# The first tile's weight products: low halves of the weights last, shorter warm-up, and every engine's order written anew

## The chip, the cores and the metric

The kernel runs on the 8 cores of one Trainium2 chip. The cores don't exchange data: core `c` works on batch element `c // 2` and stores every second token of it. The metric is the device time of the slowest core, in microseconds (us).

## What is computed

Two transformer blocks over an input of 4 batches, 512 tokens, 512 features (cut from the reference):

```python
x = x + attn_a(layernorm(x), w_qkv, b_qkv, w_dense, b_dense)   # 32 query heads, 8 key/value heads of 16, causal
x = x + ffn(layernorm(x), W_base, b_base, A_w, B_w, router_w, cores)
x = x + attn_b(layernorm(x), Wq, Wk, Wv, Wo)
x = x + ffn(layernorm(x), W_base, b_base, A_w, B_w, router_w, cores)

def ffn(x, ...):                       # a linear layer, and a low-rank mixture of 8 experts beside it
    result = x @ W_base.T + b_base
    probs = softmax(x @ router_w.T)
    mixed = einsum(per_expert(x @ A_w.T, cores), probs)
    return result + (mixed @ B_w.T) * 2
```

## The kernel before

A core computes block 1 for all 512 tokens of its batch element (four tiles of 128 tokens, numbers 0 to 3) and block 2 for its own 256 tokens (tiles 4 and 5, with keys and values of all four). All weights stay on chip.

Products are made nearly in float32: a matrix is split into a high part, rounded to the format `fp32r`, and a low part, the rest. A product is then three: high by high, high by low, low by high. For the first weight matrix, `w1`, ScalarE makes the high part (`chunk_high`, L707, from `stage` or `probs`, where the transfer lands) and VectorE the low part (`chunk_low`, L1362). `w1` comes in four chunks of 384 KB: chunks 0 and 1 are the two row halves of its left column half, chunks 2 and 3 those of its right half. All four transfers are issued at the start of SyncE's queue.

A tile of block 1 passes these steps. In brackets is the letter of each in the order strings:

- `st1` (a), `ap1` (b): statistics, and the normalised rows `xn`
- `xT` (c): four 128x128 transposes (L896) into a bank of `work`, split into `xT_hi`, `xT_lo`
- `QKV` (d), one for each half `hf` of the columns: 12 products of 384 columns (L914 high by high, L916 high by low weights, L920 low by high). VectorE drains them (L1167, L1170) and multiplies by the cosines (L1173), GpSimd by the sines (L580), `add` (e, L1182) joins the two, `split` (f) splits, `QT` (g) turns queries and keys: ten transposes for a `QT` step of block 1
- `nat` (h): scores with queries in rows (L968), from which VectorE takes the row maxima (L1231, L1227); `MT` (i) turns the maxima
- `S` (j, L998, exponential on ScalarE L769), `PV` (k, L1017), `ctx` (l), `cT` (n), `O` (o)
- `st2`, `ap2`, `fT` (p, q, r), `F24`, `mix`, `uT`, `F`, `L` (s, t, u, v, J): the second normalisation and the ffn. `lora` (w, L1044) is one product prepared for it.

Block 2 has `xP`, `KV`, `KT2` (C, D, G) for its keys. `W` (H) and `H` (I) load and round the later weights.

Each engine runs its steps in exactly the order of its string in `ORDER`; nothing is reordered at run time. Semaphores alone tie the engines together. `work` has four banks, given out in the order of TensorE's string.

`keep_warm` issues products of zeros whose result nobody reads. They stand in four places: 15 (`WARM_START`) before the first transposes, 7 (`WARM_SECOND`) before the first product, 5 (`WARM_CHUNK`) inside the first product before its second chunk, and 2 (`WARM_SCORES`) before each `nat` step of tile 0.

## Time and profile before

| | |
|---|---|
| median of 3 runs | 225.42 us (224.88 to 226.46) |
| profiled execution | 226.66 us, its slowest core's span 224.5 us |
| spans of the 8 cores | 221.3 to 224.5 us |
| TensorE busy in the span | 94% |
| VectorE, ScalarE, GpSimd busy | 73%, 63%, 39% |

The profiled execution's time is that of its slowest core's span and 2.16 us that lie around it. Busy times are from that one execution, on the slowest core if nothing else is said; busy TensorE includes the products of zeros.

### The profile page before, as it was taken

The numbers are of one execution on the slowest core, as the hardware profiler recorded it, in microseconds if no ns is written. First come the engines' busy times: TensorE is split into PE (matmuls) and PEld (weight loads), VectorE is DVE, ScalarE is ACT, GpSimd is POOL, SyncE is SP. The second block draws the span as 40 slices with busy tenths as digits, with TensorE's granted clock in tenths as the row PEclk, the third lists the DMA queues.
The fourth block names the chain that finished last, engine by engine and source line by source line (L and its number), as shares of the span: only waits on it lengthen the run. The fifth ranks groups of instructions, "written<-read, shape, count | busy, mean of one in ns | idle before, by whom it ended". The sixth has DMA issues, their size and how long they took to land.

```text
span 224.5 us, 4057 instructions; the slowest of 8 cores (221.3 to 224.5 us)
## 1 busy us (share of the span) xinstructions
PE 211.9 (94%) x1331; PEld 150.1 (67%) x1331; DVE 163.8 (73%) x486; ACT 140.5 (63%) x299; POOL 86.7 (39%) x135
## 2 busy tenths in 40 slices
PE   6879999999999999999999999989999999999873
PEld 5657968768465856648586658986786665555861
DVE  1466787888999999899676626767869999542652
ACT  2542584889882976759657782656578686695120
POOL 3833293332581130924647543494230042003030
PEclk9996999999999999999999999999999999999998
DMA  5999500300040000120023120000000000000011
GB/s 113 207 270 154 184 1 1 99 7 0 9 140 25 1 3 1 43 81 19 3 73 93 50 93 0 1 3 0 3 25 3 0 4 0 26 3 0 0 47 47
DMA packets 7539, 10.30 MB, mean 46 GB/s; under 512 B 2176, under 2 KB 4304, under 8 KB 7520
## 3 DMA queue, kind: packets, MB, share of 16 engines
q1 hardware_dynamic: 7520, 10.06, 16.3%
q8 instruction: 10, 0.16, 0.3%
q14 instruction: 9, 0.07, 0.1%
HBM read 8.91 MB, written 0.52 MB: 42 GB/s over the span
## 4 chain that ended last, share of the span: by engine, by line
PE 74%; DVE 8%; ACT 4%; DMA 4%; issue 4%; POOL 3%; SPq 2%; ACTq 0%; DVEq 0%; POOLq 0%
PE scores L998 14%; PE ctx_ps L1017 12%; PE work L968 11%; PE work L914 8%; PE work L920 7%; PE work L916 7%; PE work L896 5%; PE scores L1003 5%; DMA probs<-in_w 4%; DVE rowmax L1231 2%; POOL rstd L557 1%; PE scores L1024 1%; POOL x_sb L566 1%; PE work L1098 1%; ACT KT L745 1%
## 5 line engine op out<-in xcount | busy, mean ns | idle before, releaser
L769 ACT ACTIVATE probs<-scores 128x512 f32<-128x512 f32 (+1 forms) x128 | 66.5, 570 | 20.8 <-PE scores L998 12.0
L998 PE MATMUL scores<-QT,KT 128*128 128x512 f32 (+1 forms) x128 | 48.4, 430 | 0.0
L968 PE MATMUL work<-KT,QT 128*128 128x384 f32 (+11 forms) x144 | 43.0, 381 | 0.6 <-ACT KT L745 0.4
L1227 DVE CUSTOM_DVE_ANT_0 work<-work,seen_sb 128x288 f32<-128x288 f32 (+7 forms) x64 | 34.6, 604 | 0.3 <-PE work L968 0.3
L968 PEld LDWEIGHTS work<-KT,QT 128*128 128x128 f32 x144 | 25.4, 190 | 12.4 <-issue 5.0
L998 PEld LDWEIGHTS scores<-QT,KT 128*128 128x128 f32 x128 | 23.4, 190 | 11.8 <-ACT probs L769 5.5
L1017 PE MATMUL ctx_ps<-probs,V 128*32 128x512 f32 (+1 forms) x256 | 30.3, 574 | 0.0
L580 POOL TENSOR_TENSOR rot<-qk,sin_sb 128x160 f32<-128x160 f32 (+1 forms) x24 | 14.3, 613 | 33.1 <-DVE qk L1170 23.6
L1231 DVE TENSOR_REDUCE rowmax<-work 128x2 f32<-128x128 f32 (+7 forms) x48 | 19.9, 463 | 5.0 <-PE work L977 4.8
L914 PE MATMUL work<-w_hi,xT_hi 128*128 128x384 f32 (+1 forms) x64 | 20.6, 338 | 2.6 <-DVE w_lo L1362 2.4
L557 POOL TENSOR_TENSOR rstd<-veps,neghalf 128x1 f32<-128x1 f32 x14 | 8.6, 611 | 33.9 <-DVE veps L1146 27.1
L588 POOL TENSOR_TENSOR cT_lo<-ctx_turned,cT_hi 128x256 fp32r<-128x256 f32 x11 | 8.1, 736 | 33.2 <-ACT cT_hi L696 33.2
L916 PE MATMUL work<-w_lo,xT_hi 128*128 128x384 f32 (+1 forms) x64 | 19.0, 312 | 0.0
L1227 DVE CUSTOM_DVE_ANT_0 work<-work,seen_own_sb 128x320 f32<-128x320 f32 (+3 forms) x32 | 17.8, 626 | 0.1
L616 POOL TENSOR_TENSOR wd_lo<-stage,wd_hi 128x256 fp32r<-128x256 f32 x16 | 12.1, 789 | 14.6 <-ACT wd_hi L707 14.6
L914 PEld LDWEIGHTS work<-w_hi,xT_hi 128*128 128x128 f32 x64 | 12.1, 190 | 6.2 <-DVE w_lo L1362 2.2
L660 ACT ACTIVATE QT<-work 128x512 fp32r<-128x512 f32 x24 | 13.0, 595 | 3.8 <-PE work L896 3.7
L1227 DVE DVE_READ_ACCUMULATOR2_ANT rowmax<- 128x1 f32 x96 | 13.7, 142 | 0.0
L669 ACT ACTIVATE xn<-x_sb,offset,rstd 128x512 f32<-128x512 f32 x12 | 9.8, 817 | 6.0 <-DVE offset L1152 6.0
L914 PE MATMUL work<-wf_hi,fT_hi 128*128 128x268 f32 x48 | 12.6, 293 | 0.8 <-ACT fT_hi L696 0.8
L1017 PEld LDWEIGHTS ctx_ps<-probs,V 128*32 128x32 f32 x256 | 6.0, 108 | 10.5 <-issue 5.9
L920 PE MATMUL work<-w_hi,xT_lo 128*128 128x384 f32 (+1 forms) x64 | 12.8, 324 | 0.0
(132 smaller groups left out, 445.1 us busy)
## 6 DMA issues: line engine op xcount, KB each, us to landing
stage<-in_w SPq DMA_DIRECT2D x6, 384.0 KB, 3.1
stage<-in_wd SPq DMA_DIRECT2D x4, 512.0 KB, 5.5
stage<-in_wf SPq DMA_DIRECT2D x2, 536.0 KB, 3.9
x_sb<-in_x SPq DMA_DIRECT2D x4, 256.0 KB, 5.4
probs<-in_w SPq DMA_DIRECT2D x2, 384.0 KB, 8.6
x_own<-x_sb SPq DMA_DIRECT2D x4, 128.0 KB, 2.6
b_sb<-in_b SPq DMA_DIRECT2D x2, 192.0 KB, 8.6
QT<-minus_max SPq DMA_DIRECT2D x24, 4.0 KB
```

What stands on the lines that cost most here:

```text
L580: ins = nc.gpsimd.tensor_tensor(dst[:, :, e, :], src[:, :, 1 - e, :], tab[:, e, :].unsqueeze(1).to_broadcast([P, heads, HALF]), ALU.mult)
L616: ins = nc.gpsimd.tensor_tensor(lo[:, k, cut], src[:, k, cut], hi[:, k, cut], ALU.subtract)
L660: nc.scalar.activation(dst, src, ACT.Copy, scale=scale).then_inc(work_drained[BANK_OF[unit]], 1)
L769: nc.scalar.activation(probs[:, s % RING, lo:hi], scores[:, s % SCORE_BANKS, lo:hi], ACT.Exp).then_inc(exp_done, 1)
L914: nc.tensor.matmul(dst, turned[0][:, k, columns], weights[0][:, k, first:first + width], start=(opens and k == pieces[0]), stop=False)
L916: nc.tensor.matmul(dst, turned[0][:, k, columns], weights[1][:, k, first:first + width], start=False, stop=False)
L920: ins = nc.tensor.matmul(dst, turned[1][:, k, columns], weights[0][:, k, first:first + width], start=False, stop=(closes and k == pieces[-1]))
L968: ins = nc.tensor.matmul(bank(unit)[:, 0:len(gs) * keys], QT[:, n % QRING, q, j * P:(j + 1) * P], KT[:, layer, gs[0]:gs[-1] + 1, 0:keys], ...
L998: ins = nc.tensor.matmul(scores[:, s % SCORE_BANKS, lo:hi], KT[:, layer, g, i * P:(i + 1) * P], QT[:, n % QRING, g // 2, lo:hi], start=Tru ...
L1017: ins = nc.tensor.matmul(ctx_ps[VW * c:VW * (c + 1), lo:hi], V[:, layer, i, GH * hf + c, :], probs[:, (s + c) % RING, lo:hi], start=(i == ...
L1227: drained(nc.vector.tensor_tensor_reduce(bank(unit)[:, 0:keys], bank(unit)[:, 0:keys], seen[:, BANK - keys:BANK], 1.0, MASKED, ALU.add, AL ...
L1231: drained(nc.vector.tensor_reduce(maxima(hf)[:, e:e + len(gs), gs[0] % GH // 2, j], bank(unit)[:, 0:len(gs) * keys].rearrange("p (g k) -> ...
```

## The change

1. The two products of tile 0 (`QKV` 0, 0 and 0, 1) get a function of their own, `first_qkv`. It waits for each chunk's high part alone (`chunk_hi`), makes high by high and low by high of that chunk, and does all four products with the low parts of the weights last, with the wait for VectorE's low part (`wait_split`) only there.
2. `WARM_START`, `WARM_SECOND`, `WARM_CHUNK` go from 15, 7, 5 to 11, 5, 4: 7 products of zeros fewer.
3. All five order strings are new.

```diff
-WARM_START, WARM_SECOND, WARM_CHUNK, WARM_SCORES = 15, 7, 5, 2
+WARM_START, WARM_SECOND, WARM_CHUNK, WARM_SCORES = 11, 5, 4, 2
...
 ORDER = {
     "tensor": spelled("tensor",
-        "cddcwdgdghhhhghihhhchjdjihjhdjhcjgjikhjhjgjjhdgjhkjhjhijjjhhkkhjjhjjhjjhoojijhhkkhjjhjjhjgjjhdjhkhjjhjihjhkkhj"
+        "cdcdddgwhhhghhihhghcjhdjijhcjhdgjhkhijhjhjgjjhdhijkjhjjjhjhkkhhjgjhjjhoohjikhjhjhjhjjhkhjjhdjgjjkjhjihjhjkkhj"
...
                 for k in pieces:
-                    if unit in FIRST_PRODUCTS and k % 2 == 0:
-                        if unit == FIRST_PRODUCTS[0] and k:
-                            keep_warm(WARM_CHUNK, *zeros)
-                        wait_split(pe, 2 * unit[2] + k // 2)
                     nc.tensor.matmul(dst, turned[0][:, k, columns], weights[0][:, k, first:first + width],
...
+            def first_qkv(hf):
+                unit, x, first = ("QKV", 0, hf), tile_columns(0), hf * W_HALF
+                dst, cut = bank(unit)[:, 0:W_HALF], slice(first, first + W_HALF)
+                open_unit(unit)
+                wait_turned(("xT", 0))
+                for half in (0, 1):
+                    if (hf, half) == (0, 1):
+                        keep_warm(WARM_CHUNK, *zeros)
+                    pe.wait_ge(chunk_hi, 2 * hf + half + 1)
+                    pieces = (2 * half, 2 * half + 1)
+                    for k in pieces:
+                        nc.tensor.matmul(dst, xT_hi[:, k, x], w_hi[:, k, cut], start=(k == 0), stop=False)
+                    wait_low(("xT", 0))
+                    for k in pieces:
+                        nc.tensor.matmul(dst, xT_lo[:, k, x], w_hi[:, k, cut], start=False, stop=False)
+                for k in range(KT_HID):
+                    if k % 2 == 0:
+                        wait_split(pe, 2 * hf + k // 2)
+                    ins = nc.tensor.matmul(dst, xT_hi[:, k, x], w_lo[:, k, cut], start=False, stop=(k == KT_HID - 1))
+                close_unit(ins, unit)
```

The first place is TensorE at the second product of tile 0 (`QKV` 0, 1), the one that needs chunks 2 and 3. Before, with the two steps behind it:

```order
L914 MATMUL work<-w_hi,xT_hi 128x384 [waits w1_split]
L916 MATMUL work<-w_lo,xT_hi 128x384
L914 MATMUL work<-w_hi,xT_hi 128x384
L916 MATMUL work<-w_lo,xT_hi 128x384
L920 MATMUL work<-w_hi,xT_lo 128x384 x4
L896 MATMUL work<-ident_sb,xn 128x128 [waits xn_ready0]
L896 MATMUL work<-ident_sb,xn 128x128 x3
L1044 MATMUL ctx_ps<-probs 128x512 [waits lora_loaded]
```

The same place after, from the transposes of tile 1 on:

```order
L894 MATMUL work<-ident_sb,xn 128x128 [waits xn_ready0]
L894 MATMUL work<-ident_sb,xn 128x128 x3
L934 MATMUL work<-w_hi,xT_hi 128x384 [waits chunk_hi]
L934 MATMUL work<-w_hi,xT_hi 128x384
L937 MATMUL work<-w_hi,xT_lo 128x384 x2
L941 MATMUL work<-w_lo,xT_hi 128x384 [waits w1_split]
L941 MATMUL work<-w_lo,xT_hi 128x384
L941 MATMUL work<-w_lo,xT_hi 128x384 [waits w1_split]
L941 MATMUL work<-w_lo,xT_hi 128x384
```

The transposes of tile 1 (L896, now L894) moved ahead of this product, and `lora` (L1044) to behind the tile's first `QT`; the low parts of the weights (L916, now L941) are last, each pair behind its own wait.

The second place is ScalarE between the normalisation of tile 0 and the transposes of tile 1. Before:

```order
L707 ACTIVATE w_hi<-stage 128x2x384 [waits chunk_loaded1]
L707 ACTIVATE w_hi<-probs 128x2x384 [waits chunk_loaded2]
L707 ACTIVATE w_hi<-probs 128x2x384 [waits chunk_loaded3]
L669 ACTIVATE xn<-x_sb,offset,rstd 128x512 [waits offset_ready0]
L696 ACTIVATE xT_hi<-work 128x4x128 [waits work_filled3]
```

After:

```order
L707 ACTIVATE w_hi<-stage 128x2x384 [waits chunk_loaded1]
L669 ACTIVATE xn<-x_sb,offset,rstd 128x512 [waits offset_ready0]
L707 ACTIVATE w_hi<-probs 128x2x384 [waits chunk_loaded2]
L707 ACTIVATE w_hi<-probs 128x2x384 [waits chunk_loaded3]
L696 ACTIVATE xT_hi<-work 128x4x128 [waits work_filled2]
```

The normalisation of tile 1 (`xn`, L669) moved ahead of the rounding of chunks 2 and 3.

The third place is TensorE at the end of the program, around the last transposes of `xn` (`fT` of tile 5). Before:

```order
L920 MATMUL work<-wf_hi,fT_lo 128x268 x4
L1098 MATMUL work<-lora_sb,uT 128x268 [waits work_drained3]
L1106 MATMUL work<-lora_sb,uT 128x244
L896 MATMUL work<-ident_sb,xn 128x128 [waits xn_right,xn_ready1]
L896 MATMUL work<-ident_sb,xn 128x128 x3
```

After:

```order
L914 MATMUL work<-wf_hi,fT_lo 128x268 x4
L894 MATMUL work<-ident_sb,u 128x128 [waits work_drained2,u_ready]
L894 MATMUL work<-ident_sb,xn 128x128 [waits xn_right,xn_ready1]
L894 MATMUL work<-ident_sb,xn 128x128 x3
L1116 MATMUL work<-lora_sb,uT 128x268 [waits work_drained2]
L1124 MATMUL work<-lora_sb,uT 128x244
```

The transpose of `u` for tile 4 (`uT`) now stands directly ahead of those of `xn` for tile 5, with a wait for VectorE's `mix`. `fT` and `F24` of tile 4, which stood between the last `S` steps, moved behind the last `PV`.

## Rows read from the trace of the kernel before

**Rows 1.** The page, busy time of each engine on the slowest core.

```profile
PE 211.9 (94%) x1331; PEld 150.1 (67%) x1331; DVE 163.8 (73%) x486; ACT 140.5 (63%) x299; POOL 86.7 (39%) x135
```

**Rows 2.** The page, chain that ended last, shares of the span by engine.

```profile
PE 74%; DVE 8%; ACT 4%; DMA 4%; issue 4%; POOL 3%; SPq 2%; ACTq 0%; DVEq 0%; POOLq 0%
```

**Rows 3.** Spans of cores and mean granted clock of TensorE.

```profile
core 0: 221.6 us, clock 0.998
...
core 3: 224.4 us, clock 0.992
...
core 6: 224.5 us, clock 0.988
```

**Rows 4.** The chain in order of time, slowest core: start, duration, what.

```profile
6.32 8.76 DMA probs<-in_w
15.10 0.85 ACT w_hi L707
15.98 0.97 DVE w_lo L1362
```

**Rows 5.** Timeline of the slowest core, core 6: start, duration, engine, line [idle before].

```profile
14.07 0.84 ACT L707 ACTIVATE w_hi<-probs 128x768 fp32r<-128x768 f32 x1 [3.51 <-DMA probs<-in_w]
...
15.96 0.44 PE L914 MATMUL work<-w_hi,xT_hi 128*128 128x384 f32 x1 [1.49 <-DVE w_lo L1362]
...
17.98 1.48 PE L920 MATMUL work<-w_hi,xT_lo 128*128 128x384 f32 x4
...
28.09 0.49 PE L968 MATMUL work<-KT,QT 128*128 128x64 f32 x2
```

**Rows 6.** Timeline of core 0, from the rounding of chunk 3 on.

```profile
13.69 0.84 ACT L707 ACTIVATE w_hi<-probs 128x768 fp32r<-128x768 f32 x1 [0.18 <-DMA probs<-in_w]
...
16.39 0.87 PE L920 MATMUL work<-w_hi,xT_lo 128*128 128x384 f32 x4
...
17.63 1.12 PE L1044 MATMUL ctx_ps<-probs 16*128 16x512 f32 x2
...
20.20 0.87 PE L920 MATMUL work<-w_hi,xT_lo 128*128 128x384 f32 x4
...
24.08 0.80 PE L896 MATMUL work<-ident_r,qslot 128*128 128x128 f32 x8
...
25.14 0.49 PE L968 MATMUL work<-KT,QT 128*128 128x64 f32 x2
...
25.71 0.36 DVE L1231 TENSOR_REDUCE rowmax<-work 128x2 f32<-128x64 f32 x2 [0.22 <-PE work L977]
```

**Rows 7.** Timelines of core 2 and core 3, TensorE as chunk 2 is ready.

```profile
15.21 0.44 PE L914 MATMUL work<-w_hi,xT_hi 128*128 128x384 f32 x1 [1.44 <-DVE w_lo L1362]
...
15.62 0.44 PE L914 MATMUL work<-w_hi,xT_hi 128*128 128x384 f32 x1 [1.52 <-DVE w_lo L1362]
```

**Rows 8.** Windows of core 6 early: busy time by engine, granted clock (PEclk), DMA.

```profile
18.00:20.00 2.00, 2.00 (x9) 1.82 (x7) 0.43 (x2) 0.00 (x0) 0.85 (x2) 0.50 1.00 200
```

**Rows 9.** Windows of core 6 later: PE, PEld, DVE, ACT, POOL busy, clock.

```profile
60.00:70.00 10.00, 10.00 (x56) 6.45 (x55) 9.79 (x35) 7.03 (x14) 5.71 (x8) 1.00 0.32 97
...
150.00:160.00 10.00, 8.57 (x58) 6.33 (x58) 8.59 (x23) 5.32 (x12) 4.75 (x8) 1.00 0.00 0
```

**Rows 10.** Timeline of core 6, the end.

```profile
201.06 0.37 PE L914 MATMUL work<-wf_hi,fT_hi 128*128 128x268 f32 x1
...
202.63 0.39 PE L998 MATMUL scores<-QT,KT 128*128 128x512 f32 x1
...
207.30 0.72 DVE L1238 STREAM_TRANSPOSE ctxT<-ctx_ps 128x512 f32<-128x512 f32 x1
...
212.84 0.15 DVE L1285 TENSOR_SCALAR veps<-mv 128x1 f32<-128x1 f32 x1
...
214.56 0.66 PE L896 MATMUL work<-ident_sb,xn 128*128 128x128 f32 x4 [0.71 <-ACT xn L669]
...
215.88 0.69 DVE L1352 TENSOR_TENSOR fT_lo<-work,fT_hi 128x512 fp32r<-128x512 f32 x1 [1.49 <-ACT fT_hi L696]
```

More of the change, by code:

```diff
@@ L850, in _ @@
             uses_seen, turned_seen = [0] * WORK_BANKS, [0]
-            FIRST_PRODUCTS = [("QKV", 0, 0), ("QKV", 0, 1)]
             def open_unit(unit, needs=()):
@@ L927, in tile_columns @@
                 return slice(n % 2 * P, (n % 2 + 1) * P)
+            def first_qkv(hf):
[18 more added lines that the diff above has]
+                close_unit(ins, unit)
             def qkv(n, hf):
+                if n == 0:
+                    first_qkv(hf)
+                    return
                 x, w = (xT_hi, xT_lo), (w_hi, w_lo)
```

19 lines of the change are left out of this document (10 added, 9 removed).

## The prediction

> **What bounds the kernel now.** I read the busy times first: TensorE is busy 94% of the span and the next engine, VectorE, 73% [rows 1]. The chain that ended last is TensorE for 74% [rows 2]. So the end moves if TensorE's stream of work starts earlier, gets shorter, or loses its gaps. Then I looked at the cores one by one, because the time is that of the slowest: spans differ by 3 us although all cores run the same program [rows 3].
>
> Two things in the first 22 us explain the difference. First, the chain there goes through the transfer of the weight chunks into `probs`, then ScalarE's rounding of chunk 3, then VectorE's low part of it [rows 4]. I call t the time at which the rounding of chunk 3 starts: 13.69 on core 0 [rows 6], 15.10 on core 6 [rows 4]. On core 0 the span less t is 207.9 us. On core 6 it is 209.4, 1.5 more. That is the second thing: core 6 ran its stretch 18 to 20 us at a granted clock of 0.50, which is 1.2 of 2.4 GHz [rows 8], so that four L920 products that take 0.87 on core 0 took 1.48 [rows 5, 6], and its first `nat` product started at t + 12.99 against t + 11.45 [rows 5, 6]. What TensorE did before: it had stood idle for 1.49 us on core 6 and 1.52 on core 3, waiting for chunk 2's low part. Core 2, with 1.44 idle, kept its clock [rows 5, 7]. The two cores whose clock fell are the two slowest [rows 3].
>
> **Low parts last, and the order at the start.** Times are relative to t, with durations of core 0. Before: the second product ends at 16.39 + 0.87 = t + 3.57, then come the transposes of tile 1, `lora`, `QKV` 1, 0 (ends 20.20 + 0.87 = t + 7.38), `QT` 0, 0, `QKV` 1, 1, `QT` 0, 1 (starts at 24.08 = t + 10.39) and the first `nat` at t + 11.45 [rows 6].
>
> After: rounding of chunk 3 takes 0.84, so TensorE can take its four high products at t + 0.9. At a pace of 0.87 less some 0.2 of drain for four, 0.18 each [rows 6], they are issued by t + 1.6, and the low products of chunk 2 by t + 2.0. The low part of chunk 3 is there at 0.88 + 0.97 from the rounding's start, t + 1.85 [rows 4], so the product ends at about t + 2.4. Twelve products at 0.18 are 2.1, so `QKV` 1, 0 ends at t + 4.5 and `QKV` 1, 1 at t + 6.6. Ten transposes of `QT` 0, 0 take 0.8, `lora` 1.12 [rows 6] and two products of zeros follow: t + 8.8. The queries and keys just turned must also be drained by ScalarE. I allow 0.4 beyond that (an estimate, between 0 and 1.1) and put the first `nat` at t + 9.2, which is 2.25 earlier. But `QT` 0, 1 (0.8) is then still to be done, which leaves 1.45 of TensorE's work ahead. VectorE, counted the same way, gets to its first row maximum 2.3 earlier but owes one `add` of 0.5. **Term: -1.5 us**, bounds -2.3 (the owed steps go where the engine idles) and 0 (rival A).
>
> The rest of this stage costs nothing. ScalarE does the normalisation of tile 1 (about 0.8) ahead of chunk 2, but on core 6 it had been idle for 3.51 before that chunk landed [rows 5], and that idle time is the cover. On a core where chunk 2 lands more than 1 us sooner (core 0: t is 1.4 smaller) the cover is thin and t may move by up to 0.3, but such a core isn't the slowest. VectorE gets the drain of `QKV` 0, 0 ahead of chunk 2's low part: behind it wait chunk 2's and 3's low parts, which TensorE needs only at t + 1.6, so it hides in the same idle time. The transfers are issued as before, and nothing moves t on a late core.
>
> **Fewer products of zeros.** Seven fewer. Those in front of the transposes let `xT` start up to 1 us earlier, but everything up to chunk 2's landing at 14.07 [rows 5] waits for that transfer anyway: 0 on the path. What they can cost is the clock. After the change TensorE has finished product one by some 12.6 us on a core like core 6 (my sum of the same pieces) and then has only four transposes to do until chunk 2's high part at 14.07 + 0.84 + 0.05 = 14.96. Before, it was idle 1.49 there; now it is idle about 1.0 + 0.8 around the transposes. I expect the late cores to lose their clock as before, at the same price, 1.5: **term 0**, bounds -1.5 (kept) and +3.6 (rival B).
>
> **The end.** `fT` (0.4) and `F24` of tile 4 (201.06 to 202.63, 1.57) leave the stretch of `S` and `PV` [rows 10], which shortens TensorE's work before the last `PV` by 1.9. They go behind it, where TensorE waited. ScalarE's exponentials in that stretch are nearly as long as TensorE's work, so I count 1.6 of the 1.9. Against it stands the longer chain behind: before, `fT` of tile 5 starts 7.26 after `ctxT` (214.56 against 207.30), with `veps` at 5.54 [rows 10]. Now VectorE has `fT_lo` of tile 4 (0.69, as that of tile 5 [rows 10]) and the router's three smaller instructions (0.7 together, an estimate from that row by their sizes) in front of its steps, and `mix` (0.5, estimated likewise) ahead of `uT`, part of them in time in which it waited, behind which `fT` of tile 5 is queued on TensorE: about +1.0. **Term: -0.6**, bounds -0.9 and +1.0.
>
> **The middle.** The chief gap of TensorE is between the blocks: 1.43 us idle in 150 to 160 [rows 9]. The new order puts `xP` and `KV` of tiles 0 and 1 among the last `S` steps, so that the keys of block 2 are ready sooner; some of this gap should close. Chunks 12 and 13 are now rounded back to back, with one chunk's rounding more on ScalarE there, and the second `wd1` chunk is loaded behind SyncE's wait for `MT`; I find both ahead of their readers. **Term: -0.4**, bounds -1.8 and +1.0.
>
> Sum: -1.5 + 0 - 0.6 - 0.4 = -2.5. Against the profiled execution: 224.5 - 2.5 = 222.0, with the 2.16 around it 224.2. That execution lay 1.24 above the median of 225.42, so the forecast for the median is 222.9.
>
> **Rivals.** A: the head start is eaten. VectorE is busy for 9.79 of 10 us in 60 to 70 [rows 9]; if there VectorE sets the pace, with its own debts from the start, only the end's term is left: 224.8. For it: TensorE reads busy 10.00 in the same window, and both can't be the bound. Against it: the spans of cores follow t one for one over 200 us (207.9 after t on core 0, and 209.4 less the clock's 1.5 on core 6), so a late start is never caught up and an early one should not be lost. The Trainium skill (Perfetto Trace Analysis, Identifying the Most-Contended Engine) says that busy time of matmuls is a bad measure of how near TensorE is to its limit, and the busy share of weight loads a good one. The row has 67% for them; by that rule rival A gains and the sum would be its 224.8. The one-for-one rule of the cores is why I give it less.
>
> B, the other side: the clock. If the late cores lose it before chunk 2 is ready, while TensorE does little but transposes, and stay at 1.2 GHz until about 21 us, the 36 products of `QKV` 0, 1 and of tile 1 run at (1.48 - 0.87) / 4 = 0.15 more each: 5.2 us, 3.6 beyond the loss already in the old time, so 226.5. It is slower than before from 17 products at low clock beyond today's on (2.5 / 0.15). For it: shorter warm stretches and the added idle time. Against it: the late cores ran these dense products at 1.2 GHz before too, and it cost them only 1.5.
>
> C: the late cores keep the clock, since TensorE no longer has one idle stretch of 1.5 but two shorter ones around the transposes: -1.5 more, 221.4. The Trainium skill (TensorE: Matmul & The Clock Gate, Part 4) says that transposes don't count as TensorE's being busy in the way products do. By that rule the two stretches are one, C fails and B gains. No row here shows a clock after transposes alone.
>
> **Chances and range.** Forecast 0.45 (its own range 222.0 to 224.2), A 0.25, B 0.12, C 0.18. A measurement tells this kernel from no change at about 1%, so faster means below 223.2 and slower above 227.7. Faster: C, and six tenths of the forecast's cases, with a few of A: 0.48. Slower: the upper part of B, 0.09. Within 1%: the rest, 0.43. For 8 in 10 the range reaches from C to B's middle: 221.2 to 226.2.
>
> **What would show it.** The trace after should have t unchanged on late cores (14.8 to 15.1), the second product ending at t + 2.4, the first `nat` product at t + 9.2, spans less t of about 205.4 where the clock stays; `fT` of tile 5 starting 8.2 after `ctxT`. The forecast is wrong if first `nat` comes early and the span doesn't follow, if the clock reads 0.50 before 15 us on late cores, or if a new gap appears around 180 us at the low part of chunk 13.

## The result: 1.0 us faster, less than half of the forecast

The changed kernel takes 224.70 us (median of 20 runs), the kernel before 225.79 (median of 20). The ratio is 0.9956, with a 95% interval of 0.9937 to 0.9976: 0.44% or 1.0 us faster, where I had forecast 2.5. It lies within 1% of no change, inside the range. Ratios, and the spans of undisturbed cores below, are of fast runs alone: in a slow run the cores of one half of the chip, or of both, show a lower clock, and the time is some per cent longer.

The page of the changed kernel, busy times on its slowest core (core 4), to be read against [rows 1]:

```profile
PE 211.4 (95%) x1324; PEld 148.6 (67%) x1324; DVE 165.6 (74%) x486; ACT 140.5 (63%) x299; POOL 87.2 (39%) x135
```

And its cores, which answer to [rows 3]:

```profile
core 0: 221.4 us, clock 1.000
...
core 4: 222.5 us, clock 0.992
```

One core lost its clock early here, two did before. The spans of the cores have drawn together at the top: 222.5 is the slowest where 224.5 was, but core 0 went only from 221.6 to 221.4. Core 0 has a full clock in both traces, so the work is best compared there.

The start of core 0, TensorE, ScalarE and VectorE, against [rows 6] (start, duration, engine, line, and in brackets the idle time before it and what ended it):

```profile
12.59 0.81 ACT L669 ACTIVATE xn<-x_sb,offset,rstd 128x512 f32<-128x512 f32 x1 [2.48 <-DVE offset L1170]
13.46 0.66 PE L894 MATMUL work<-ident_sb,xn 128*128 128x128 f32 x4 [0.90 <-ACT xn L669]
14.29 0.85 ACT L707 ACTIVATE w_hi<-probs 128x768 fp32r<-128x768 f32 x1 [0.15 <-DMA probs<-in_w]
16.00 1.00 PE L941 MATMUL work<-w_lo,xT_hi 128*128 128x384 f32 x4
23.51 0.49 PE L986 MATMUL work<-KT,QT 128*128 128x64 f32 x2
25.29 0.85 PE L894 MATMUL work<-ident_r,qslot 128*128 128x128 f32 x8
```

t is 14.29. The second product ends at 17.00 = t + 2.7, and the first `nat` product (L986) starts at 23.51 = t + 9.22, with `QT` 0, 1 (25.29) still owed. That is close to the forecast; in absolute time the first `nat` is 1.63 us earlier. But the end of the span hardly followed. Later marks of core 0 show where the 1.63 us went. First before, then after: the 81st exponential (the first one of block 2), and the last `ctxT`; after the change also `mix` and the transposes behind it.

```profile
166.41 2.31 ACT L769 ACTIVATE probs<-scores 128x512 f32<-128x512 f32 x4
...
204.47 0.72 DVE L1238 STREAM_TRANSPOSE ctxT<-ctx_ps 128x512 f32<-128x512 f32 x1
```

```profile
165.86 1.09 ACT L769 ACTIVATE probs<-scores 128x512 f32<-128x512 f32 x2
...
203.04 0.72 DVE L1256 STREAM_TRANSPOSE ctxT<-ctx_ps 128x512 f32<-128x512 f32 x1 [4.18 <-PE ctx_ps L1035]
...
210.30 0.89 DVE L1359 SCALAR_TENSOR_TENSOR u<-e,erec,f 128x128 f32<-128x128 f32 x1
...
211.24 0.33 PE L894 MATMUL work<-ident_sb,u 128*128 128x128 f32 x1 [1.05 <-DVE u L1359]
211.41 0.60 PE L894 MATMUL work<-ident_sb,xn 128*128 128x128 f32 x4
```

| stretch, core 0 | before | after | difference |
|---|---|---|---|
| t | 13.69 | 14.29 | +0.60 |
| t to the first `nat` | 11.45 | 9.22 | -2.23 |
| first `nat` to the 81st exponential | 141.27 | 142.35 | +1.08 |
| 81st exponential to the last `ctxT` | 38.06 | 37.18 | -0.88 |
| last `ctxT` to the end | 17.16 | 18.39 | +1.23 |
| span | 221.63 | 221.43 | -0.20 |

The end behaves as its two halves were described: less work ahead of `ctxT`, a longer chain behind it. `fT` of tile 5 starts 8.37 after `ctxT` (8.2 forecast), behind `uT` of tile 4, which waited for VectorE's `mix` (0.89 long, `u` L1359).

In 150 to 160 most of TensorE's gap has closed: core 6, whose windows stand in [rows 9], now reads 9.78 where it read 8.57 (window, its length, then busy time of PE, PEld, DVE, ACT, POOL, the clock, DMA):

```profile
150.00:160.00 10.00, 9.78 (x77) 8.51 (x76) 7.86 (x21) 5.42 (x12) 3.03 (x6) 1.00 0.01 2
```

So the closed gap and the early start are both real, and still the stretch that holds the gap got longer by 1.08. Something between 24 and 166 us costs more than it did.

### The profile page after: what moved, and what is told of

Its sections match the earlier page's. It is cut to its first block, busy times and chain, and to the rows that moved or that the text cites. A ratio compares the mean times of both kernels' runs of the same rounds, so it can differ in the third digit from the quotient of the medians.

```text
span 222.5 us, 4047 instructions; the slowest of 8 cores (221.2 to 222.5 us)
## 1 busy us (share of the span) xinstructions
PE 211.4 (95%) x1324; PEld 148.6 (67%) x1324; DVE 165.6 (74%) x486; ACT 140.5 (63%) x299; POOL 87.2 (39%) x135
## 4 chain that ended last, share of the span: by engine, by line
PE 83%; DVE 6%; DMA 3%; ACT 3%; issue 2%; SPq 1%; POOL 1%; DVEq 0%; ACTq 0%
PE scores L1016 15%; PE ctx_ps L1035 13%; PE work L986 13%; PE work L908 8%; PE work L914 8%; PE work L910 8%; PE work L894 7%; PE scores L1021 5%; DMA x_sb<-in_x 3%; PE work L1116 2%; PE scores L1042 1%; PE work L1124 1%; PE work L995 1%; DVE u L1359 1%; DVE work L1245 1%
## 5 line engine op out<-in xcount | busy, mean ns | idle before, releaser
L1016 PE MATMUL scores<-QT,KT 128*128 128x512 f32 (+1 forms) x128 | 49.4, 430 | 0.0
L986 PE MATMUL work<-KT,QT 128*128 128x384 f32 (+11 forms) x144 | 45.5, 391 | 0.8 <-ACT qk L660 0.3
L986 PEld LDWEIGHTS work<-KT,QT 128*128 128x128 f32 x144 | 25.6, 190 | 14.0 <-issue 5.4
L580 POOL TENSOR_TENSOR rot<-qk,sin_sb 128x160 f32<-128x160 f32 (+1 forms) x24 | 14.9, 639 | 31.6 <-DVE qk L1188 26.1
L557 POOL TENSOR_TENSOR rstd<-veps,neghalf 128x1 f32<-128x1 f32 x14 | 8.6, 613 | 43.8 <-DVE veps L1164 38.5
L908 PE MATMUL work<-w_hi,xT_hi 128*128 128x256 f32 (+1 forms) x56 | 17.3, 328 | 0.1
L1256 DVE STREAM_TRANSPOSE ctxT<-ctx_ps 128x512 f32<-128x512 f32 x12 | 8.5, 711 | 11.2 <-PE ctx_ps L1035 11.2
L910 PE MATMUL work<-w_lo,xT_hi 128*128 128x256 f32 (+1 forms) x56 | 16.2, 307 | 0.0
L669 ACT ACTIVATE xn<-x_sb,offset,rstd 128x512 f32<-128x512 f32 x12 | 9.7, 811 | 9.1 <-DVE offset L1170 9.1
L1021 PE MATMUL scores<-later_sb,eye_sb 128*128 128x512 bf16 x32 | 12.5, 390 | 0.0
```

The costliest lines, as they stand in the source:

```text
L580: ins = nc.gpsimd.tensor_tensor(dst[:, :, e, :], src[:, :, 1 - e, :], tab[:, e, :].unsqueeze(1).to_broadcast([P, heads, HALF]), ALU.mult)
L908: nc.tensor.matmul(dst, turned[0][:, k, columns], weights[0][:, k, first:first + width], start=(opens and k == pieces[0]), stop=False)
L910: nc.tensor.matmul(dst, turned[0][:, k, columns], weights[1][:, k, first:first + width], start=False, stop=False)
L986: ins = nc.tensor.matmul(bank(unit)[:, 0:len(gs) * keys], QT[:, n % QRING, q, j * P:(j + 1) * P], KT[:, layer, gs[0]:gs[-1] + 1, 0:keys], ...
L1016: ins = nc.tensor.matmul(scores[:, s % SCORE_BANKS, lo:hi], KT[:, layer, g, i * P:(i + 1) * P], QT[:, n % QRING, g // 2, lo:hi], start=Tru ...
L1021: ins = nc.tensor.matmul(scores[:, s % SCORE_BANKS, lo:lo + mask.shape[-1]], eye_sb[:], mask[:], start=False, stop=True)
```

## Experiments

All orders are lists of the same steps. At some places both kernels have done exactly the same steps on every engine. There one can take the orders of one kernel up to the place and those of the other from it on. Such places used here are TensorE's 8th step, its 135th (about 95 us), its 202nd (about 130 us, ahead of the border between the blocks) and its 299th, near the end. Joined at TensorE's 13th step, the two orders end in a deadlock: engines wait for each other's semaphores for ever, so that kernel has no time. Every ratio below is against the kernel before, run beside it on the same chip. Beside the median I give the mean span of all cores whose mean clock was 0.995 or more ("undisturbed cores"), since it is nearly free of the clock: 222.1 for the kernel before (222.4 to 222.5 beside the runs of the three sections that begin with "The new function with the late orders"), 221.5 for the changed kernel. The changed kernel itself was timed beside the kernel before only in the result above, so a comparison of another run with it goes by two differences to the kernel before.

### The new product function alone

```diff
-                    if unit in FIRST_PRODUCTS and k % 2 == 0:
...
+                if n == 0:
+                    first_qkv(hf)
+                    return
```

> The kernel before with one thing changed: the two products of tile 0 are made by the new function, low parts of the weights last. All orders and the products of zeros are as before. If a head start passes through to the end, the second product ends near t + 2.4 where it ended at t + 3.57 before (t is the start of the rounding of chunk 3), the first row-score product about 1.1 earlier, and the median is 1.1 us lower, 224.3. If what TensorE gains at the start is taken back by waits later on (rival A), the first row-score product is earlier by as much and the median stays within 0.3 of the kernel before.

Measured: 225.40, ratio 0.9969 (0.9939 to 0.9999), undisturbed cores 221.20 against 222.11. On core 6, t is 13.92 and the first `nat` is here:

```profile
15.63 0.87 PE L941 MATMUL work<-w_lo,xT_hi 128*128 128x384 f32 x4
...
24.36 0.49 PE L986 MATMUL work<-KT,QT 128*128 128x64 f32 x2
```

That is t + 10.44 where it was t + 11.45, and seven cores read the same within 0.01. From the first `nat` to the end nothing changed: 196.2 to 197.1, before 196.0 to 196.7. So a head start of 1.0 passes through the old middle whole. On 12 of 72 core spans the clock was low (before 15 of 208), and by the ratio 0.7 of it is left; I read the difference as the price of the low clocks.

### The end alone, and everything but the end

The end of the orders, from TensorE's 299th step on (`r` is `fT`, `s` `F24`, `j` `S`, `k` `PV`):

```diff
-        "...jkjjjkjrjjjkjjjsjjjkjjjkkuoovJrsvuJ"
+        "...jkjjjkjjjkjjjjjjkjjjkkorosvurJsvuJ"
```

> The kernel before, with only the end of the orders replaced by the changed kernel's (TensorE from its 299th step, VectorE from its 186th, ScalarE from its 221st, GpSimd and SyncE have no difference there). The recorded end term is -0.6. The trace after shows the chain behind the last context transpose 1.2 longer, so with 1.6 of TensorE's work out of the stretch before it I now expect -0.4: 225.0. If the work taken out of that stretch was hidden beside ScalarE's exponentials, the gain of 1.6 is not there and the kernel is slower, by up to 1.2.

> The changed kernel with the end of its orders replaced by that of the kernel before (same places as in the run of the end alone). If the terms of the start and the middle hold as recorded, it is 1.9 below the kernel before, 223.5. If the end's term of -0.4 to -0.6 is all that the changed kernel has, it is level with the kernel before, 225.4. If the end is a loss in the changed kernel, it is faster than the changed kernel.

Measured: the end alone 225.77, ratio 0.9998 (0.9971 to 1.0026), undisturbed cores 222.49 against 222.11. Start and middle without it 226.54, ratio 1.0041 (1.0011 to 1.0071), undisturbed 223.15. On core 0 of the end alone the 81st exponential to the last `ctxT` took 37.05 instead of 38.06, and the rest 17.99 instead of 17.16: one gained, 0.8 lost. On cores 2, 4 and 5 the first stretch didn't shrink at all (38.1 to 38.5), and over the cores it is a small loss. Start and middle without the end came out slower than all three expectations. So in the changed kernel the same end is worth about 1.7 (223.15 against 221.49): with the new middle and the old end, the stretch to the last `ctxT` takes 39.9 on six cores and 40.8 and 40.9 on the other two, where the changed kernel takes 37.2. The parts are not independent here.

### The start in a short form

First 8 steps of TensorE, 18 of VectorE and 7 of ScalarE as in the changed kernel, then the old orders:

```diff
-        "cddcwdgdghhhhghihhhc...
+        "cdcdddgwghhhhghihhhc...
```

> The changed kernel's start (new product function, fewer products of zeros, new orders for the first 8 steps of TensorE, 18 of VectorE, 7 of ScalarE), then the orders of the kernel before on all engines to the end. Both turns of tile 0 (QT 0, 0 and 0, 1) stand ahead of the first row-score product, as before. In the run of the new function alone, core 2's first row-score product came 1.0 earlier after t and the rest of the kernel followed it to the end within 0.1. So if head starts pass through the old middle, the first row-score product is at t + 10.0 against t + 11.4 and the median 0.8 to 1.2 lower than the kernel before (1.4 less 0.3 to 0.6 for the floor that ScalarE's new order puts under t), about 224.6. Rival A (eaten by VectorE): level with before.

Measured: 227.15, ratio 1.0088 (1.0055 to 1.0120): slower. TensorE of core 0 ahead of the first `nat`:

```profile
24.77 1.23 PE L894 MATMUL work<-ident_r,qslot 128*128 128x128 f32 x8 [1.19 <-DVE qk L1188]
...
26.57 0.83 PE L986 MATMUL work<-KT,QT 128*128 128x64 f32 x2
```

and the clock there, windows of the same core:

```profile
24.00:26.00 2.00, 1.24 (x10) 1.27 (x10) 1.11 (x4) 0.47 (x1) 1.30 (x3) 0.57 0.63 244
26.00:28.00 2.00, 2.00 (x11) 1.36 (x10) 0.36 (x2) 1.96 (x6) 1.42 (x3) 0.50 0.05 10
```

`QT` 0, 1 needs a bank of `work`, and the four banks are full until VectorE has drained `QKV` 1, 1 (`qk`, L1188). Ahead of `nat` it waits 1.19 for that, and during this wait the clock falls to 0.50, 1.2 of 2.4 GHz. The clock was low on 35 of 48 core spans. Cores 2 and 4 had the same wait of 1.19 and kept the clock: their first `nat` comes at t + 11.57 and t + 11.21, against t + 11.45 in the kernel before. So in this order, with both products of tile 1 ahead of `QT` 0, 0, there is no head start unless `nat` products stand ahead of `QT` 0, 1, and the owed `QT` is the price of the early `nat`. The old order, with the new function, keeps its head start of 1.0 with both `QT` steps ahead of `nat`.

### The late orders, the early orders, and the short start with the late ones

`W` below is the place at about 130 us (TensorE's step 202, VectorE's 128, ScalarE's 152, GpSimd's 43, SyncE's 16).

```diff
 # late_new:        before up to W, changed kernel's orders from W
 # early_new:       changed kernel up to W, orders of before from W
 # start_and_late:  the short start, before up to W, changed kernel's from W
```

> The kernel before up to about 130 us (TensorE's 202nd step, VectorE's 128th, ScalarE's 152nd, GpSimd's 43rd, SyncE's 16th, where both kernels have done the same steps), then the changed kernel's orders to the end. From the 80th exponential to the last one, core 2 took 74.1 us before and 69.1 after the change, although only 1.9 of TensorE's work was moved out of that stretch. If that is a true gain of the late orders (theory M: the changed kernel loses in its first half what it wins in the second), this kernel is 2 to 4 faster than before, 222.4. If the late orders only work off a debt that the new first half had run up (theory D), this kernel is within 0.8 of before.

> The reverse: the changed kernel up to the same place at about 130 us, then the orders of before. Relative to the first row-score product, core 2 has its 80th exponential 5.3 later after the change, and absolutely 3.0 later. By theory M this kernel is 1.5 to 3.5 slower than before, 228. By theory D (the debt is one of order only and both rests work it off) it is within 1 of before.

> The short start, then the orders of before up to the same place at about 130 us, then the changed kernel's. By theory M with head starts that pass through: 3 to 5 lower than before, 221.4, and faster than the changed kernel by 2 or more. By theory D with rival A: within 0.8 of before. If the two gains are independent, it is lower than before by the sum of what the short start and the late orders give alone.

Measured:

| run | median | ratio (interval) | undisturbed cores, before beside it |
|---|---|---|---|
| late orders | 224.25 | 0.9945 (0.9915 to 0.9976) | 220.57, 222.13 |
| early orders | 226.41 | 1.0039 (1.0009 to 1.0070) | 222.90, 222.13 |
| short start and late | 225.78 | 1.0004 (0.9977 to 1.0031) | 220.90, 222.13 |

The late orders alone are worth 1.6, the early ones cost 0.8: together -0.8, and the changed kernel has -0.6. Theory M has the signs right, with smaller sizes than I gave it. Theory D allowed the late orders 0.8, and they are worth 1.2 by the ratio and 1.6 on undisturbed cores; what the early orders cost lies within theory D's bound too and decides nothing. The short start keeps its loss (67 of 96 core spans had a low clock). Core 0 of the late orders, at the border of the blocks and at the marks:

```profile
140.00:150.00 10.00, 9.80 (x80) 9.14 (x79) 7.38 (x24) 7.58 (x18) 4.82 (x9) 1.00 0.01 2
150.00:160.00 10.00, 9.79 (x79) 8.55 (x78) 7.82 (x23) 5.41 (x14) 3.74 (x8) 1.00 0.01 2
```

```profile
25.74 0.49 PE L968 MATMUL work<-KT,QT 128*128 128x64 f32 x2
...
165.20 1.09 ACT L769 ACTIVATE probs<-scores 128x512 f32<-128x512 f32 x2
```

Core 0 of the kernel before, the same two windows:

```profile
140.00:150.00 10.00, 9.08 (x74) 8.41 (x72) 6.42 (x18) 6.23 (x15) 8.22 (x13) 1.00 0.01 2
150.00:160.00 10.00, 9.34 (x70) 7.51 (x69) 8.40 (x24) 5.73 (x13) 2.99 (x6) 1.00 0.01 2
```

About 1.2 of TensorE's idle time is gone, and the 81st exponential comes 139.46 after the first `nat` instead of 141.27. This is the middle term, 1.8 where I had 0.4. Core 0 of the early orders:

```profile
23.15 0.49 PE L986 MATMUL work<-KT,QT 128*128 128x64 f32 x2
...
167.18 2.28 ACT L769 ACTIVATE probs<-scores 128x512 f32<-128x512 f32 x4
```

144.03 instead of 141.27: the new orders up to 130 us take 2.8 longer from the first `nat` on. Of this, 0.8 is the owed `QT` (estimated by its ten transposes). The other 2.0 was in no term of my sum, and it is nearly as large as the whole head start.

The traces also show where it goes. At some steps of TensorE both orders have done the same on that engine, and the next step can be timed from the first `nat`. The `MT` step behind 24 such steps and the `PV` step behind 106, before and in the changed kernel, core 0:

```profile
36.62 0.27 PE L984 MATMUL work<-ident_sb,rowmax 128*80 128x128 f32 x1
...
81.21 1.92 PE L1017 MATMUL ctx_ps<-probs,V 128*32 128x512 f32 x16
```

```profile
35.59 0.27 PE L1002 MATMUL work<-ident_sb,rowmax 128*80 128x128 f32 x1
...
81.78 1.92 PE L1035 MATMUL ctx_ps<-probs,V 128*32 128x512 f32 x16
```

From the first `nat` that is 11.48 and 56.07 before, 12.08 and 58.27 after; all eight cores read these differences (0.6 and 2.2) within 0.15. Behind 135 steps it is 2.6 (71.6 and 74.1). So 0.6 is lost in the first 12 us, 1.6 more between about 36 and 81 us, and little behind it. In that stretch TensorE does four `nat` products in a row where the old order has two, two `S` products, and two again. First before, then after:

```profile
59.58 0.59 PE L968 MATMUL work<-KT,QT 128*128 128x352 f32 x2
60.00 0.63 PE L998 MATMUL scores<-QT,KT 128*128 128x512 f32 x2
60.47 0.48 PE L968 MATMUL work<-KT,QT 128*128 128x352 f32 x2
```

```profile
57.50 0.53 DVE L1245 CUSTOM_DVE_ANT_0 work<-work,seen_sb 128x320 f32<-128x320 f32 x1
57.83 1.63 PE L986 MATMUL work<-KT,QT 128*128 128x352 f32 x4
57.94 0.53 DVE L1245 CUSTOM_DVE_ANT_0 work<-work,seen_sb 128x320 f32<-128x320 f32 x1
58.39 0.53 DVE L1245 CUSTOM_DVE_ANT_0 work<-work,seen_sb 128x320 f32<-128x320 f32 x1
```

Four products take 1.63, the pace of the row maxima on VectorE, one in 0.45, where each pair of the old order takes 0.59 or 0.48: I read it as each waiting for a bank of `work` that a row maximum gives back, while the profile counts TensorE as busy. That is one such place; how much of the 2.0 all such places make is not added up.

### The new function with the late orders, with old and with fewer zeros

```diff
 # product_and_late: orders of late_new, with first_qkv
 # product_late_fewer_zeros: the same, and
-WARM_START, WARM_SECOND, WARM_CHUNK, WARM_SCORES = 15, 7, 5, 2
+WARM_START, WARM_SECOND, WARM_CHUNK, WARM_SCORES = 11, 5, 4, 2
```

> The kernel before with the new product function, the old products of zeros and the old orders up to about 130 us, then the changed kernel's orders (the same place as in the run of the late orders). Each part alone gave 0.9969 and 0.9945 of before. If the two are independent, as the later start of the rest on every core suggests, the ratio is their product, 0.9914 or about 223.5 us, and it is faster than the changed kernel, 224.7. If the new orders of the first half are needed for the gain of the second (theory D), it is no better than the late orders alone, 224.3.

> As the run before it, with the fewer products of zeros (11, 5, 4) too. With the new product function and the old zeros no core lost its clock; with the short start, which has the fewer zeros, several cores had 384-column products of over 0.45. If the zeros are what kept the clock, cores here lose it after the wait for chunk 2 (price 1.5 on those cores, median about 1 higher than the run before it). If the clock fell there because of the new order (transposes of tile 1 in the gap), nothing changes: within 0.3.

> The new function, the old zeros and orders up to about 130 us, the changed kernel's after it, once more: 0.991 of before as in its first run, if parts add. With the old zeros its cores should lose their clock about as rarely as in the kernel before.

Measured: 224.14, ratio 0.9908 (0.9873 to 0.9944); with fewer zeros 224.58, ratio 0.9931 (0.9901 to 0.9961); the first once more 224.30, ratio 0.9911 (0.9869 to 0.9953). The product of the single ratios was 0.9914: the parts add, as far as intervals of 0.35% can tell. Undisturbed cores read 220.28 and 220.09, which is 2.2 and 2.4 below the kernel before beside them; the changed kernel was 0.6 below. **This version beats both kernels**: it leaves out the new early orders and the fewer zeros. Against the changed kernel the intervals of the ratios still touch, and the undisturbed cores carry the verdict.

With fewer zeros the undisturbed cores are level (220.26), but the clock was low on 36 of 96 core spans, against 22 of 96 in the two runs with the old numbers. Core 2 with fewer zeros:

```profile
14.96 0.62 PE L934 MATMUL work<-w_hi,xT_hi 128*128 128x384 f32 x2 [2.32 <-ACT w_hi L707]
...
17.43 1.49 PE L941 MATMUL work<-w_lo,xT_hi 128*128 128x384 f32 x4
```

The zeros shorten the idle time before chunk 2, here 2.32. In this order, without the transposes of tile 1 in the gap, they seem to count, though the medians (0.9908 and 0.9931) are not told apart. The price of a low clock is what I had: its first `nat` comes at t + 11.95, against t + 10.44 on cores that kept it, 1.5.

### The old number of zeros in the changed kernel, and earlier statistics

```diff
 # after_old_zeros
-WARM_START, WARM_SECOND, WARM_CHUNK, WARM_SCORES = 11, 5, 4, 2
+WARM_START, WARM_SECOND, WARM_CHUNK, WARM_SCORES = 15, 7, 5, 2
 # after_early_stats, VectorE's order
-        "abcIaIbdIIced...
+        "abcaIIbdIIced...
```

> The changed kernel with the old numbers of products of zeros (15, 7, 5). They delay TensorE by up to 1 in front of the first transposes, where the path goes through ScalarE and VectorE to the normalisation of tile 1 (start of that at 12.5 to 13.1 after the change). If the zeros keep the clock, fewer slow cores and a median 0.3 to 0.6 lower; if they only delay, t moves up and it is 0.3 to 0.8 higher; if neither, within 0.3 of 224.7.

> The changed kernel with VectorE's statistics of tile 1 ahead of chunk 0's low part instead of behind it, nothing else. In the changed kernel ScalarE normalises tile 1 at 12.5 to 13.1, held by these statistics and GpSimd's rstd, and chunks 2 and 3 are rounded straight behind it: a floor under t. Here the normalisation should start about 0.8 sooner, t go back to what the transfer sets (13.3 to 14.0 on most cores), the first row-score product 0.3 to 0.6 sooner, and the median 0.3 to 0.6 lower than the changed kernel, 224.2. If the step that I had put at nothing really costs nothing, t and the median stay.

Measured: old zeros 225.97, ratio 0.9979 (0.9947 to 1.0011), undisturbed cores 222.02. Earlier statistics 225.89, ratio 0.9993 (0.9969 to 1.0017), undisturbed 222.56. Taken against the kernel before beside them (222.4), the undisturbed cores are 0.4 lower with the old zeros and 0.1 higher with the earlier statistics, where the changed kernel is 0.6 lower. So the earlier statistics cost about 0.7, and the old zeros can't be told from the new. With the old zeros t is later (mean of the cores 14.62 against 14.25, where executions of one start differ by as much), and the clock is not kept better (low on 11 of 88, against 9 of 160). That points to fewer zeros with the new start and old zeros without it; neither is shown.

The earlier statistics show one thing that holds the normalisation of tile 1. VectorE of core 3:

```profile
9.72 0.69 DVE L1162 BATCH_NORM_STATS2 stats<-x_sb 128x6 f32<-128x512 f32 x1 [0.84 <-DMA x_sb<-in_x]
```

They waited for the landing of tile 1, on the eight cores until 9.22 to 10.63, and the low parts of chunks 0 and 1 now waited behind them. In the changed kernel they start at 9.85 to 10.43, on three cores at the landing and on five straight behind chunk 0's low part. So my expectation was wrong: VectorE's order held them by little, as the tile lands hardly sooner. And `offset`, the last step ahead of the normalisation, now stands behind both low parts and starts 2.75 after the statistics instead of 2.41.

### In which half of the early orders the time goes

```diff
 # second_part_old: the changed kernel, with the orders of before from about 95 to 130 us
 # product_and_later_half: first_qkv, orders of before up to about 95 us, then the changed kernel's
```

> The changed kernel with the orders of before between about 95 and 130 us (TensorE's steps 136 to 202, VectorE's 95 to 128, ScalarE's 97 to 152, GpSimd's 23 to 43, SyncE's 15 and 16; at both places the two kernels have done the same steps). If the 2 us that the new orders lose before 130 us are lost in this part, the 81st exponential comes up to 2 sooner after the first row-score product than in the changed kernel and the median is near 222.9. If they are lost before 95 us, it stays at the changed kernel's 224.7, within 0.3. If VectorE takes back whatever TensorE gains (rival A), it doesn't matter whose orders stand here: also within 0.3.

> The kernel before with the new product function, its old zeros and its old orders up to about 95 us, then the changed kernel's orders. Against the run of the new function with the late orders, it has the new orders between 95 and 130 us too. If the loss is in that part, it is up to 2 slower than that run; if the loss lies before 95 us, it is level with it (0.991 of before).

Measured: 227.04, ratio 1.0056 (1.0031 to 1.0081), and 230.81, ratio 1.0149 (1.0109 to 1.0190). Both come out above either expectation. First `nat` to the 81st exponential on core 0, all four with the new orders from 130 us on:

| | old orders from 95 to 130 us | new orders there |
|---|---|---|
| old orders up to 95 us | 139.46 | 144.30 (142.99 on core 3) |
| new orders up to 95 us | 143.37 | 142.35 |

In the second run 22 of 24 core spans had a low clock. TensorE of core 0, and the clock behind:

```profile
103.31 0.48 PE L986 MATMUL work<-KT,QT 128*128 128x480 f32 x1 [2.60 <-DVE x_sb L1348]
```

```profile
104.00:106.00 2.00, 2.00 (x10) 0.20 (x8) 1.75 (x7) 1.78 (x3) 0.53 (x1) 0.50 0.00 0
```

TensorE waits 2.60 for VectorE and then loses its clock. VectorE itself stood idle for 2.81 until GpSimd had added a bias (L566):

```profile
102.84 0.41 DVE L1348 TENSOR_TENSOR x_sb<-work,x_sb 128x244 f32<-128x244 f32 x1 [2.81 <-POOL x_sb L566]
```

Core 3 had the same wait and kept the clock: its 142.99 is the figure without the low clock. So behind the old first part the new orders from 95 to 130 us cost 3.5, 2.60 of it in one wait that neither kernel has, and the low clock adds about 1.3 on core 0. Behind the new first part the same orders give 1.0 back. Orders of adjacent stretches fit each other and can't be priced apart. The marks behind 106 and 135 steps, read inside one kernel, need no joint: by them nearly all of the loss of the early orders is made before about 95 us.

### Does VectorE set the pace there?

Two pairs of kernels with 64 more instructions on VectorE, each timed once. First writes of 4 zeros, then maxima over 64 columns of a mask, each behind or ahead of a row maximum, none read by anyone:

```diff
+                    nc.vector.memset(unread[:, 4 * times_unread[0]:4 * (times_unread[0] + 1)], 0.0)
...
+                    nc.vector.tensor_reduce(unread[:, slot:slot + 1], seen_sb[:, 0:64], AX_X, ALU.max)
```

> The kernel before, with a write of 4 zeros per partition to a tile that nobody reads, on VectorE ahead of each of its 64 single-head row maxima of tiles 0 to 3 (all of them between about 50 and 115 us). Each should take 0.06 to 0.1, together 4 to 6. If VectorE sets the pace there (rival A), the 48th exponential, which comes 69.9 after the first row-score product, comes 3 to 5 later, and so does the end. If TensorE sets it and VectorE has slack, it moves by less than 1.

> The changed kernel with the same 64 writes on VectorE. Its 48th exponential comes 74.8 to 75.3 after the first row-score product. If VectorE sets the pace in the new orders alone (which would explain their loss), it moves by 3 to 5 here and by less than 1 in the kernel before. If it sets the pace in both, it moves by 3 to 5 in both; if in neither, the loss of the new orders isn't VectorE's.

The writes told nothing. Each is 0.062 long and ran beside a row maximum; VectorE's busy time up to the 48th exponential of the kernel before was 62.81 of 69.82 (62.76 of 69.88 without them), and neither the 48th exponential nor the end moved (times 224.26 and 223.82).

> The kernel before with a maximum over 64 columns of a mask, into a tile that nobody reads, on VectorE behind each of its 64 single-head row maxima of tiles 0 to 3 (about 50 to 115 us). From the reductions in the trace (128 by 2 maxima over 128 columns take 0.215) I expect 0.1 to 0.15 of VectorE each, 4 to 6 of it before the 48th exponential, 6 to 10 in all. VectorE was idle for only 7.1 of the 69.9 up to the 48th exponential. If VectorE sets the pace (rival A), that exponential comes later by nearly all of this, 4 or more after the first row-score product, and the end by 6 or more. If TensorE has the last word, by less than half of it.

> The changed kernel with the same load. If its new orders are the ones that VectorE paces and the old are not, its 48th exponential moves by 4 or more and that of the kernel before by less than 2. If both move by the same, VectorE paces both stretches, and what the new orders lose there is VectorE's work done earlier or idle time of VectorE, not a wait of TensorE's own.

These did. VectorE of core 0 of the kernel before, without and with the load, the same four row maxima:

```profile
54.95 0.45 DVE L1227 CUSTOM_DVE_ANT_0 work<-work,seen_sb 128x288 f32<-128x288 f32 x1
...
56.58 0.70 DVE L1238 STREAM_TRANSPOSE ctxT<-ctx_ps 128x512 f32<-128x512 f32 x1
```

```profile
56.28 0.45 DVE L1228 CUSTOM_DVE_ANT_0 work<-work,seen_sb 128x288 f32<-128x288 f32 x1
...
56.65 0.21 DVE L1233 TENSOR_REDUCE unread<-seen_sb 128x1 f32<-128x64 bf16 x1
...
58.30 0.70 DVE L1243 STREAM_TRANSPOSE ctxT<-ctx_ps 128x512 f32<-128x512 f32 x1
```

Four row maxima take 2.02 instead of 1.63, so one added instruction costs VectorE 0.10, about 5 us for the 50 ahead of the 48th exponential. That exponential moved by 3.0 before (69.88 to 72.91 after the first `nat`) and by 2.8 after (74.84 to 77.62); the times were 228.26 and 227.94. VectorE's busy time up to the mark grew by 4.0 and 4.4. So between a good half and three quarters of the load comes through, in the old orders as in the new: VectorE has a large say in the pace, and not the only one. The difference between them is therefore not that one of them waits for VectorE and the other doesn't. In both VectorE is nearly full up to the 48th exponential, idle 7.1 of 69.88 and 7.9 of 74.84, and the new orders give it 4.2 more to do ahead of that exponential. How much of the lost 2.0 is VectorE's work done earlier, and how much the waits of four `nat` products in a row that the traces show, is not settled.

## Why the prediction was wrong, point by point

- **What bounds the kernel.** Half right. A head start does travel to the end one for one, but only with the same orders behind it (the new function alone: 1.0 gained at the first `nat`, 0.9 on undisturbed cores at the end). I drew the rule from cores that all ran the same program, and then used it for another program.
- **"Low parts last, and the order at the start", -1.5.** The first half of this step was right: product's end at t + 2.7 (2.4), first `nat` at t + 9.22 (9.2), `QT` 0, 1 owed. **This is the step that failed:** the term said that 2.25 less the owed 0.8 would be left. From t to the 81st exponential the early orders gain 2.23 and give back 2.76, 2.2 of it by TensorE's 106th step. I priced the new orders from 25 to 130 us at nothing beyond the owed steps, though the change rewrites them all. In the prediction's terms the true value is +0.5 instead of -1.5.
- **"The rest of this stage costs nothing".** On the mean it held, as far as one execution tells: t is 14.25 over the eight cores, 14.30 before, and executions with the old start read 13.8 to 14.5. But it is not free on single cores: on five of eight t stands exactly 1.45 behind the start of the normalisation of tile 1, without any wait for a transfer, and on core 0 it moved by 0.60, not 0.3. The cover of 3.51 was counted up to chunk 2's landing, but the normalisation can't start before tile 1 has landed and its statistics are made, at 12.50 to 13.09, and that leaves little of it.
- **"Fewer products of zeros", term 0.** It held, price included: the clock was low on 9 of 160 core spans after the change and on 47 of 640 before, and such spans were 1.6 longer (223.07 against 221.49). Putting the old zeros back changed nothing that can be told from the noise. Core 4 of the changed kernel shows the price: four L941 products take 1.48, as four L920 did on core 6 in [rows 5], and the clock is 0.50 as in [rows 8].

```profile
17.00 1.48 PE L941 MATMUL work<-w_lo,xT_hi 128*128 128x384 f32 x4
```

```profile
14.00:16.00 2.00, 1.92 (x9) 1.67 (x10) 1.67 (x3) 2.00 (x4) 2.00 (x2) 0.80 0.88 255
16.00:18.00 2.00, 2.00 (x8) 2.00 (x8) 1.83 (x3) 0.12 (x2) 0.01 (x1) 0.50 1.05 192
```

- **"The end", -0.6.** Its two halves read -0.9 ahead of `ctxT` where I had counted 1.6, and +1.2 behind it where I had +1.0; behind the old middle it gains nothing (0.9998), behind the new one it is worth about 1.7. A single price was the error. That ScalarE's exponentials hid the rest of the work taken out is my reading, and no run shows it. `mix` took 0.89, not 0.5.
- **"The middle", -0.4.** The mechanism was right (keys of block 2 sooner, the gap closes), the size was 1.8. With the end behind it, it is what makes the changed kernel faster at all.
- **The sum.** Relative to t, on core 0: -2.2 + 2.8 - 1.7 - 0.9 + 1.2 = -0.8, and the later t takes 0.6 of that there. Over all undisturbed cores -0.6 is left, and 1.0 in the median, where the slowest core counts. The two large errors, +2.0 at the start and -1.4 in the middle, have opposite signs. With the first alone the kernel would have been no faster than before: that it came out faster, as forecast, is luck in that part.
- **Rival A** gave 224.8 and was nearest, but for another reason. VectorE does have a say (3.0 of 5 us of load), yet behind the new function alone the old middle passed a head start on whole, so VectorE alone doesn't eat it; the new orders do, in part by waits for VectorE's row maxima. The Trainium skill (Perfetto Trace Analysis, Identifying the Most-Contended Engine) says that the busy time of matmuls doesn't tell how near TensorE is to its limit, and names the busy share of weight loads as one measure that does. By that rule TensorE, at 67% in the profile of the changed kernel too, leaves another engine a part in the pace, and the load on VectorE agrees: 3.0 us for 5.
- **Rival B** didn't happen in the changed kernel. (Its price had a slip: 36 products at 0.15 are 5.4, not 5.2, which makes it 226.7 or 226.8.) The short start lost 0.9% with a low clock on 35 of 48 core spans, but at another place, in a wait for VectorE at about 24 us. **Rival C** didn't happen: low clocks were about as frequent as before. The Trainium skill (TensorE: Matmul & The Clock Gate, Part 4) says that transposes don't count as busy in the way products do. By that rule C had to fail, and the trace agrees in so far as core 4 lost its clock between 14 and 16 us although its longest idle time in the 4 us ahead was 0.90, with the transposes behind that. The other cores had the same wait and the same transposes and kept their clock, and no run isolates the transposes.
- **What would show it.** The first sign of a wrong forecast came true: the first `nat` was early and the span didn't follow. The other two didn't: no clock of 0.50 before 15 us, and TensorE reads busy 10.00 of 10 from 180 to 190 us on core 0.

## What to carry to other kernels

A head start at the front is only worth what the orders behind it leave of it: where a change rewrites them too, price each stretch between two places at which both versions have done the same steps, and don't carry over a rule that was read from cores that run one program. When a change bundles several edits and moves little, exchange stretches at such places and test their sum: here the best kernel was two of the edits without the others, at 0.991. Read each exchanged kernel's trace at the joint before pricing a stretch by it: a joint can make a wait of its own, here 2.60 us at 103 us, and the low clock behind it. And where the next step of one engine can be timed in both versions at steps with the same work behind them, the traces of the two kernels alone locate the loss.

## What was not expected of the hardware

- The length of the idle time alone doesn't tell whether TensorE keeps its clock. Core 0 of the late orders stood idle for 1.77 before chunk 2's products and kept 2.4 GHz, while core 0 of the run with the new function and the later half lost it after 1.39 (here in this order). My reading of [rows 5, 7], 1.44 kept and 1.49 lost, was too neat.

```profile
15.16 0.44 PE L914 MATMUL work<-w_hi,xT_hi 128*128 128x384 f32 x1 [1.77 <-DVE w_lo L1362]
...
14.10 0.62 PE L934 MATMUL work<-w_hi,xT_hi 128*128 128x384 f32 x2 [1.39 <-ACT w_hi L707]
```

- A VectorE instruction of 0.062 us beside an independent longer one costs nothing, and one of 0.21 costs 0.10: what counts is how far the starts of the next instructions move, not its duration.
- VectorE's low parts of chunks 2 and 3 ran beside GpSimd's `rot` in the changed kernel. The first still took 0.96 on seven of eight cores, and the second 1.15 on core 0 and 1.27 to 1.29 on six others, instead of the 0.97 of [rows 4]. As both had `rot` beside them, GpSimd alone doesn't explain it; the cause is open. The two together on core 0:

```profile
14.18 2.15 DVE L1380 TENSOR_TENSOR w_lo<-probs,w_hi 128x768 fp32r<-128x768 f32 x2 [0.33 <-ACT w_hi L707]
```
